# Differential attention: where, among the heads of the last batch, the back end and routing of the preceding batch run

**Trace summary.** The page is one execution under the profiler, slowest core; times in us unless marked ns, Lnnn a source line. Parts: engine busy times, 40 slices in busy tenths (PEclk is TensorE's granted clock), DMA queues, the critical chain, the costliest instruction groups (busy, mean ns, idle before and its releaser), DMA issues. The chain is left out here.

```text
span 878.8 us, 13890 instructions
## 1 busy us (share of the span) xinstructions
PE 636.0 (72%) x3477; PEld 451.1 (51%) x3478; DVE 555.9 (63%) x1589; ACT 387.1 (44%) x1190; POOL 331.5 (38%) x414
## 2 busy tenths in 40 slices
PE   4879999568788888820779888888774208999940
PEld 1336667457677777610555444454343106877830
DVE  3667765676566566538547999898995404544538
ACT  2544443252233333310347998697872003444520
POOL 2000110015777777730232132165364552555530
PEclk9999999757898989975896999899997557999975
DMA  9999200023777873354999900002021216999847
GB/s 304 304 361 343 92 0 1 4 70 94 232 237 241 245 211 124 102 238 193 252 299 203 209 14 1 1 27 98 9 108 61 101 68 207 340 350 346 283 174 308
DMA packets 150813, 150.63 MB, mean 171 GB/s; under 512 B 20215, under 2 KB 140206, under 8 KB 148707
## 3 DMA queue, kind: packets, MB, share of 16 engines
q1 hardware_dynamic: 138466, 113.70, 43.6%
q0 software_dynamic: 12288, 36.27, 12.1%
HBM read 94.25 MB, written 57.48 MB: 173 GB/s over the span
## 5 line engine op out<-in xcount | busy, mean ns | idle before, releaser
L1876 ACT ACTIVATE diff_prob<-diff_p_s,diff_neg_max 128x256 f32<-128x256 f32 x256 | 118.6, 497 | 1.3 <-DVE diff_neg_max L2007 1.3
L867 POOL DMA_INDIRECT moe_xg<-xn_rows,moe_row x64 | 69.4, 1085 | 60.9 <-issue 56.7
L1299 POOL DMA_INDIRECT plane_rows<-moe_y,moe_plane x64 | 62.2, 972 | 67.8 <-ACT moe_y L1373 46.2
L2007 DVE TENSOR_REDUCE diff_neg_max<-diff_p_s 128x4 f32<-128x1024 f32 x64 | 77.9, 1218 | 5.7 <-PE diff_p_s L1716 5.7
L956 PE MATMUL moe_bank<-all_ring,moe_xgT 128*128 (+1 forms) x256 | 78.4, 433 | 0.0
L884 POOL DMA_INDIRECT plane_rows<-moe_y,moe_add_row x64 | 66.1, 1033 | 31.5 <-issue 14.8
L1740 PE MATMUL diff_p_o<-diff_mixT,diff_v_pad 128*32 128x256 f32 x256 | 73.1, 412 | 6.4 <-ACT diff_mixT L1885 6.3
L1597 POOL DMA_INDIRECT slot_rows<-diff_rows,diff_slot x64 | 63.2, 987 | 29.5 <-issue 24.1
L1323 PE MATMUL moe_bank<-all_ring,moe_xgT 128*128 128x256 f32 x256 | 67.8, 388 | 0.2 <-SPq L1248 0.2
L1037 ACT ACTIVATE moe_act_g<-moe_bank 128x128 f32<-128x128 f32 x64 | 17.7, 277 | 108.7 <-PE moe_bank L956 107.7
L395 PE MATMUL gla_pa<-gla_xnT,gla_wqk_head 128*128 128x512 f32 x128 | 58.4, 599 | 6.8 <-DVE gla_ks L655 5.0
(11 more groups left out here) (290 smaller groups left out, 1472.9 us busy)
## 6 DMA issues: line engine op xcount, KB each, us to landing
all_ring<-in_L_ffn_w_gate_dram SPq DMA_DIRECT2D x128, 128.0 KB
all_ring<-in_L_ffn_w_up_dram SPq DMA_DIRECT2D x128, 128.0 KB
all_ring<-in_L_ffn_w_down_dram SPq DMA_DIRECT2D x32, 512.0 KB
plane_rows<-all_zero SPq DMA_DIRECT2D x16, 1024.0 KB, 10.9
moe_ranks<-plane_rows SPq DMA_DIRECT2D x16, 1024.0 KB, 7.0
moe_xg<-slot_rows SPq DMA_DIRECT2D x32, 329.0 KB, 6.6
slot_rows<-all_zero SPq DMA_DIRECT2D x8, 1024.0 KB, 13.5
slot_rows<-all_zero SPq DMA_DIRECT2D x8, 292.0 KB, 13.9
```

Source lines behind the costliest of these rows:

```text
L867: pool.indirect_dma_start(xg[k][:, :], None, table[:, :], bass.IndirectOffsetOnAxis(ap=row[k // FIN][:, k % FIN:k % FIN + 1], axis=0), bou ...
L1299: pool.indirect_dma_start(planes[:, :], bass.IndirectOffsetOnAxis(ap=plane[e // FIN % 4][:, e % FIN:e % FIN + 1], axis=0), y[e % NY][:, :] ...
L1876: act.activation(prob[h % 2][:, t, i, :], p_s[h % 2][:, i, t, :], ACT.Exp, bias=neg_max[h % 2][:, 2 * i + t:2 * i + t + 1], accum_out=sums ...
L2007: dve.tensor_reduce(neg_max[h % 2][:, :], p_s[h % 2].rearrange("p a b s -> p (a b) s"), AX_X, ALU.max, negate=True).then_inc(s.max_ready, 1)
```

**Timings so far.**

- time, median of 3 runs: 878.02 us (874.49 to 881.76)
- profiled execution: its own time / span: 881.04 us / 878.8 us
- granted TensorE clock, mean: 0.863
- busy, share of span: PE 72%, DVE 63%, ACT 44%, POOL 38%
- last 16 scatters of the attention begin / first load of the last mixture: 697.28 us / about 725.6 us

**Reference program.**

```python
x = L0_attn_a_hidden_states                      # (4, 256, 256) float32
x = x + _L0_attn_a_ref(_layernorm(x), ...)       # gated linear attention
x = x + _L0_ffn_ref(_layernorm(x), ...)          # mixture of experts
x = x + _L0_attn_b_ref(_layernorm(x), ...)       # differential attention
x = x + _L0_ffn_ref(_layernorm(x), ...)          # mixture of experts, same weights

def _L0_attn_b_ref(x, Wq, Wk, Wv, Wo, ...):      # H = 16, HD = 8
    q, k = rope(x @ Wq.T), rope(x @ Wk.T)        # b, t, H, 2, HD each
    p1 = softmax(q1 . k1 * scale); p2 = softmax(q2 . k2 * scale)
    attn = p1 @ v - lam * (p2 @ v)
    attn = attn * rsqrt(mean(attn ** 2) + EPS) * gamma * (1 - LAMBDA_INIT)
    return attn @ Wo.T

def _moe(x, gate_w, w_gate, w_up, w_down):       # E = 64, K = 8, C = 128, F = 128
    probs = softmax(x2 @ gate_w.T)
    top_w, top_i = top_k(probs, K)
    flat_e = top_i.reshape(-1)
    onehot = one_hot(flat_e, E)
    pos = sum(cumsum(onehot, axis=0) * onehot, axis=-1) - 1
    valid = pos < C
    loc = flat_e * C + minimum(pos, C - 1)
    xg = zeros((E * C + 1, d)).at[where(valid, loc, E * C)].set(x2[tok])
    h = silu(xg @ w_gate) * (xg @ w_up)
    y = (h @ w_down)[loc] * where(valid, flat_w, 0)
    return zeros((T, d)).at[tok].add(y)
```

**Change tried.** Steps of the back end get a table of heads each. For batches 1 and 2 the table holds the heads of before. During the heads of batch 3 the back end of batch 2 runs two to four heads earlier: the norm of the outputs at head 6 for 8, the projection at 8 for 10, the norm and the rows both at head 9 for 11 and 12, the choice at 12 for 15. The places, the exponentials of the routing and the keys of batch 2, which stood behind the last head, come at head 13, its weights at 14. POOL does the three Newton steps of the root in one go at head 5 and numbers the tokens at head 12. Its scatters of batch 1 end at head 12, and four scatters of batch 2 come at heads 14 and 15, which leaves 12 behind the last head.

```diff
--- before.py
+++ after.py
@@ -56,6 +56,12 @@
 PIECES_FROM = 1
 TABLE_PARTS = 8
 SCATTERS = {2: 1, 8: 2, 9: 2, 10: 2, 11: 1, 12: 2, 13: 2, 14: 2, 15: 2}
+LAST_SCATTERS = {2: 2, 4: 1, 6: 2, 7: 2, 8: 2, 9: 2, 10: 2, 11: 2, 12: 1}
+OWN_SCATTERS = {14: 2, 15: 2}
+BACK_STEPS = dict(sums=4, norm_o=8, turn_o=9, copy_oT=10, project=10, add=10, norm=11, rows=12, turn_x=13, copy_xT=14,
+                  logits=14, copy_logits=15, choose=15)
+LAST_STEPS = dict(sums=4, norm_o=6, turn_o=7, copy_oT=8, project=8, add=8, norm=9, rows=9, turn_x=10, copy_xT=11,
+                  logits=11, copy_logits=12, choose=12, exps=13, places=13, keys=13, weights=14)
 XPAIRS = 8
 BACK, NEWTON = 3, 3
 FIRST_SPLIT = (2, 3)
@@ -1537,6 +1543,10 @@
             high = out[:, :, 0, :]
             return high.unsqueeze(2).to_broadcast([P, 2 * GROUP, 2, HD]), low, src.unsqueeze(2).to_broadcast([P, 2 * GROUP, 2, HD])
 
+        def at(b, name):
+
+            return (LAST_STEPS if b == BATCH - 1 else BACK_STEPS).get(name)
+
         with nc.Block() as block:
 
             @block.sync
@@ -1617,14 +1627,22 @@
                         if b > 0:
                             if h in (BACK, BACK + 1):
                                 weigh_outputs(b - 1, h - BACK)
-                            if BACK + 2 <= h < BACK + 2 + NEWTON:
+                            if BACK + 2 <= h < BACK + 2 + NEWTON and b < BATCH - 1:
                                 root_of_squares(b - 1, h - BACK - 2)
-                            if h == AH - 1:
+                            if h == BACK + 2 and b == BATCH - 1:
+                                for i in range(NEWTON):
+                                    root_of_squares(b - 1, i)
+                            if h == (AH - 4 if b == BATCH - 1 else AH - 1):
                                 number_tokens(b - 1)
                         if b > 1:
-                            first = sum(SCATTERS.get(k, 0) for k in range(h))
-                            for k in range(first, first + SCATTERS.get(h, 0)):
+                            table = LAST_SCATTERS if b == BATCH - 1 else SCATTERS
+                            first = sum(table.get(k, 0) for k in range(h))
+                            for k in range(first, first + table.get(h, 0)):
                                 place_rows(b - 2, k)
+                        if b == BATCH - 1:
+                            first = sum(OWN_SCATTERS.get(k, 0) for k in range(h))
+                            for k in range(first, first + OWN_SCATTERS.get(h, 0)):
+                                place_rows(b - 1, k)
 
                 pool.memset(v_pad[:, :, :, :, :], 0.0).then_inc(s.v_zero, 1)
                 for n in range(NT):
@@ -1636,7 +1654,7 @@
                     steps(b)
                 for t in range(2):
                     weigh_outputs(BATCH - 1, t)
-                for k in range(2 * TOPK):
+                for k in range(sum(OWN_SCATTERS.values()), 2 * TOPK):
                     place_rows(BATCH - 2, k)
                 number_tokens(BATCH - 1)
                 for k in range(2 * TOPK):
@@ -1820,14 +1838,16 @@
                         if b > 0:
                             if h == 2:
                                 turn_outputs(b - 1)
-                            if h == 9:
+                            if h == at(b, "turn_o"):
                                 turn_o(b - 1)
-                            if h == 10:
+                            if h == at(b, "project"):
                                 project_o(b - 1)
-                            if h == 13:
+                            if h == at(b, "turn_x"):
                                 turn_x(b - 1)
-                            if h == 14:
+                            if h == at(b, "logits"):
                                 logits_of(b - 1)
+                            if h == at(b, "places"):
+                                places_of(b - 1)
 
                 scores_of(0, 0)
                 pe.wait_ge(s.turn_step, 3 * NT)
@@ -1840,7 +1860,6 @@
                 turn_mix(BATCH - 1, AH - 1)
                 values_of(BATCH - 1, AH - 2)
                 values_of(BATCH - 1, AH - 1)
-                places_of(BATCH - 2)
                 turn_outputs(BATCH - 1)
                 turn_o(BATCH - 1)
                 project_o(BATCH - 1)
@@ -1926,12 +1945,14 @@
                         if b > 0:
                             if h == 1:
                                 copy_outputs(b - 1)
-                            if h == 10:
+                            if h == at(b, "copy_oT"):
                                 copy_oT(b - 1)
-                            if h == 14:
+                            if h == at(b, "copy_xT"):
                                 copy_xT(b - 1)
-                            if h == 15:
+                            if h == at(b, "copy_logits"):
                                 copy_logits(b - 1)
+                            if h == at(b, "exps"):
+                                route_exps(b - 1)
                         n = AH * b + h
                         if n >= 1:
                             copy_mix(*divmod(n - 1, AH))
@@ -1948,7 +1969,6 @@
                 for b in range(BATCH):
                     sequence(b)
                 copy_mix(BATCH - 1, AH - 1)
-                route_exps(BATCH - 2)
                 copy_outputs(BATCH - 1)
                 squares_of(BATCH - 1)
                 copy_oT(BATCH - 1)
@@ -2159,18 +2179,22 @@
                         if b > 0:
                             if h == 2:
                                 outputs_of(b - 1)
-                            if h == 4:
+                            if h == at(b, "sums"):
                                 sums_of(b - 1)
-                            if h == 8:
+                            if h == at(b, "norm_o"):
                                 norm_outputs(b - 1)
-                            if h == 10:
+                            if h == at(b, "add"):
                                 add_outputs(b - 1)
-                            if h == 11:
+                            if h == at(b, "norm"):
                                 norm_of(b - 1)
-                            if h == 12:
+                            if h == at(b, "rows"):
                                 rows_of(b - 1)
-                            if h == 15:
+                            if h == at(b, "choose"):
                                 choose(b - 1)
+                            if h == at(b, "keys"):
+                                keys_of(b - 1)
+                            if h == at(b, "weights"):
+                                weights_of(b - 1)
                         if h in SPLIT_STEPS and b + 1 < BATCH:
                             split_upper(b + 1, SPLIT_STEPS.index(h))
 
@@ -2179,8 +2203,6 @@
                 for b in range(BATCH):
                     sequence(b)
                 keep_inverses(BATCH - 1)
-                keys_of(BATCH - 2)
-                weights_of(BATCH - 2)
                 outputs_of(BATCH - 1)
                 sums_of(BATCH - 1)
                 norm_outputs(BATCH - 1)
```

**Effect.** The edit hardly moved the run time (+0.46%).

The changed kernel takes 883.35 us (878.96 to 887.78 over 22 runs); the kernel before, run beside it, 879.41 us (874.49 to 888.47 over 22 runs). The ratio is 1.0046, 95% interval 1.0027 to 1.0065: the change makes the kernel slower by 3.9 us by the medians, and by 2.4 to 5.7 us by the interval.

A forecast was written before the change was run, and what follows sets the result against it. DVE was taken to set the pace until the last head, then batch 3's serial back end. 2.4 us later last mix minus 1.2 us gained behind it, less some slack, gave about +0.8 us: 878.8 us, range 874.8 to 882.3.

The forecast's parts named there:

- POOL's scatters are off the path: Behind the last head: POOL sat idle 5.35 us until batch 3's weights came, so the four moved scatters are worth nothing.
- Work on DVE ahead of the last mix: Among the heads: choosing (1.2 us) plus keys and weights (2.4 us) add 3.6 us; the last mix ends about 2.4 us later.
- 0.4 us of slack: DVE in the last two heads, which have no maxima: some slack, lowering the sum of 1.2 us to about +0.8 us.
- 1.2 us gained behind the last mix: Behind the last head: without batch 2's keys and weights on DVE, batch 3's outputs start about 1.2 us sooner.
- The stop behind the rows of batch 2: DVE's 2.49 us wait at head 15 moves to heads 10 to 12 and becomes 1.3 us; 1.2 us come back.
- The strongest way to a faster kernel: Batch 2's routing fits wholly in DVE's waits, PE and ACT not standing still near the end: some 3 us gained, 875 us.

**Why the prediction was wrong.**

The direction was right and the size was not: +0.8 us was forecast (878.8 us, range 874.8 to 882.3, from a median before of 878.02 over three runs), and +3.9 us came (883.35 against 879.41 over 22 runs each). Of the 4.5 us between 878.8 and 883.35, 1.4 are the median of before, which is higher over more runs; the other 3.1 are the change. The largest of its parts is one step: a gain of 1.2 us behind the last head was counted on, and 0.2 us more were paid there, a miss of 1.4 us. The work ahead of it cost 0.7 us more than forecast, the back end of batch 3 came out 0.1 us shorter, and 1.2 us are found in no stretch of the traces. With the missing 1.4 us the time would have been about 881.9 us, inside the range; but so it would with the median of before at 878.02, so that the size of the miss is in part the small sample behind that median.

**Main cause.** In the last batch (batch 3) the choice, keys and weights of the preceding batch (batch 2) now stand in DVE's queue ahead of the last mix (the step in which DVE joins the two softmaxes of head 15), and the last mix ends 2.7 us later (49.75 us from head 0 to its end, for 47.07). What was to be gained behind it, 1.3 us, was eaten by PE at half its clock, and the outputs of the last batch start 5.51 us after the last mix for 5.29; with PE kept at its full clock by added transposes they started 3.99 us after it. Everything behind hangs on these outputs in a chain of fixed length (27.4 us to the weights, 21.0 us of scatters, 8.2 us to the next part), so that of the 2.9 us 2.75 arrive at the last mixture.

**POOL's scatters are off the path: right.** The prediction gave the moved scatters no worth. Before the change POOL already waited 5.35 us for the last weights with all 16 scatters of the batch ahead in its queue; now it waits 9.01. With only the scatters put back as before, the stretches stayed (49.56 and 5.48 us for 49.75 and 5.51).

**Work on DVE ahead of the last mix: right in kind, too low in size.** Forecast were 3.6 us of work added, 1.2 of DVE's 2.49 us of waiting given back, 2.4 us net, less 0.4 us of slack: 2.0 us. DVE's busy time from head 0 to the last mix grew from 42.6 to 46.1 us, and its waits behind the rows shrank from 2.49 to 0.65 + 0.79 = 1.44 us. The measured 2.7 us are near the 2.4. The 0.4 us of slack in the last two heads was taken off without a figure behind it, and it isn't there while the keys stand in head 13: DVE goes from the keys to the mixes of heads 14 and 15 without a wait. The parts don't add up one to one, though: with the routing put back behind the last head 1.5 of its 2.4 us came back, with the choice put back as well 0.4 of its 1.2, and 0.8 us stayed with the early back end. With less work on it DVE waits for ACT's exponentials instead (0.81 us ahead of the last mix with the routing put back, 0.56 and 0.91 us with the choice put back too).

**1.2 us gained behind the last mix: wrong, the largest miss.** Without the keys and weights behind the last head, the outputs of the last batch were to start 1.2 us sooner after the last mix; they start 0.2 us later. The 1.2 us were worked out from durations of the kernel before, where PE ran at its full clock behind the last mix: 0.66 us for the last turn and 1.91 for the last values. In the changed kernel they take 1.12 and 2.98. PE's timeline, the kernel before first, then the changed one:

```profile
663.72 0.66 PE L1727 MATMUL diff_p_t<-all_cf,diff_mix 128*128 128x128 f32 x4 [1.49 <-DVE diff_mix L2028]
664.31 1.91 PE L1740 MATMUL diff_p_o<-diff_mixT,diff_v_pad 128*32 128x256 f32 x8
```

```profile
665.33 1.12 PE L1745 MATMUL diff_p_t<-all_cf,diff_mix 128*128 128x128 f32 x4 [1.22 <-DVE diff_mix L2048]
666.38 2.98 PE L1758 MATMUL diff_p_o<-diff_mixT,diff_v_pad 128*32 128x256 f32 x8
```

Busy time of each engine and granted clock in stretches of 2 us, the kernel before first, then the changed one:

```profile
core 0: us, PE busy (x) PEld busy (x) DVE busy (x) ACT busy (x) POOL busy (x), PEclk, DMA share, GB/s
660.00:662.00 2.00, 2.00 (x14) 1.30 (x13) 0.00 (x0) 2.00 (x8) 0.00 (x0) 1.00 0.16 54
662.00:664.00 2.00, 0.52 (x6) 0.28 (x4) 1.58 (x7) 0.94 (x4) 0.00 (x0) 1.00 0.00 0
664.00:666.00 2.00, 2.00 (x12) 0.93 (x10) 0.90 (x7) 1.25 (x5) 0.00 (x0) 1.00 0.00 0
```

```profile
core 0: us, PE busy (x) PEld busy (x) DVE busy (x) ACT busy (x) POOL busy (x), PEclk, DMA share, GB/s
660.00:662.00 2.00, 1.29 (x7) 0.36 (x5) 1.86 (x9) 2.00 (x8) 0.00 (x0) 1.00 0.01 4
662.00:664.00 2.00, 0.55 (x4) 0.42 (x4) 1.89 (x9) 0.70 (x4) 0.00 (x0) 1.00 0.00 0
664.00:666.00 2.00, 0.78 (x4) 0.67 (x4) 1.30 (x5) 0.60 (x1) 0.97 (x1) 0.79 0.03 8
666.00:668.00 2.00, 2.00 (x7) 0.76 (x6) 0.00 (x0) 0.60 (x1) 1.60 (x2) 0.50 0.43 163
```

Before, PE was busy for 2.00, 0.52, 2.00 us of each 2 us from 660 to 666, and the clock stayed at 1.00. It was still working off what had piled up behind the rows of batch 2, and had one wait, of 1.49 us. In the changed kernel it was busy for 1.29, 0.55 and 0.78 us: the pile is worked off heads earlier, and since the keys and weights stand ahead of the last two mixes on DVE, PE waits 1.47 and then 1.22 us for them. The clock fell to half (2.4 to 1.2 GHz) in the third of these stretches, just before the last turn began. It did so in all three profiles with this order of work and nothing added on PE, one of them with the scatters as before, and in none of the three with the routing behind the last head, in all of which the last turn and values took 0.66 and 1.91 us. With the early back end kept and only the routing put back, PE had waits of 0.69 and 1.51 us there and the clock stayed at 1.00. With transposes of no use added in PE's waits for the last two mixes it stayed at 1.00, and the outputs started 3.99 us after the last mix: 5.29 - 3.99 = 1.3 us, about the gain that was forecast. The Trainium skill, page "TensorE: Matmul & The Clock Gate", section "What's actually happening", says that "the default state is throttled, and activity releases the throttle". The rows above agree: what fell was PE's activity, and the clock after it.

**The stop behind the rows of batch 2: right in size, in part by luck.** The prediction put 1.3 us for what stays of DVE's wait, without a figure behind it, and gave the standstill of PE and ACT as its cause; 1.44 us at heads 11 and 12 were measured. PE waits 3.27 us for the rows there and then works at half its clock: turn, values and turn of the mix take 1.10, 1.92 and 0.92 us. With 22 transposes added in that wait too they took 0.66, 1.05 and 0.66 us, both waits of DVE went, and the last mix came 1.6 us sooner after the rows (15.73 us for 17.30), though PE could turn the rows no sooner after they were written. So it was the clock behind the stop that cost DVE the time, and not the stop alone. With PE kept busy in both places the heads and the way to the outputs took 52.18 us, against 52.36 before the change: with PE kept at its full clock there, the new order costs nothing and gains next to nothing. The kernel before works at half clock behind its rows too (1.11 us for the turn and 1.92 for the values), and was not tried with PE kept busy, so this does not compare the two orders at the same clock.

**The strongest way to a faster kernel** was that the routing fits into DVE's waits. It doesn't: the routing is 2.4 us of work on DVE, the wait it was to fill was 2.49 us long at head 15 and is now two of 0.65 and 0.79 us at heads 11 and 12, ahead of the routing.

What stays open: the interval of the ratio reaches from 2.4 to 5.7 us and the trace accounts for 2.75. Whether the mean cost is higher, for instance because half clocks further up in the heads come more often in the changed kernel, a few profiles can't tell. That the clock falls behind the last mix rests on three profiles of three; for the other timed runs it is not shown. The 1.5 and 1.6 us that PE's full clock gives back are read from one trace each. The timed runs don't show them: with PE kept busy the ratios to the kernel before were 1.0017 and 1.0011, each within 0.3 to 0.4%, and with only the scatters put back, at the same half clock as in the changed kernel, it was 1.0017 as well.

**What to carry to other kernels.**

Moving work from behind a loop into its last rounds pays only if the engine that takes it has waits to fill there, or if the work held up more behind the loop than it will ahead of it. Here neither was so. Behind the last head the 2.4 us of keys and weights ran in part while the last mix was still on its way through PE and ACT, and taking them away was worth 1.3 us at best; ahead of the last mix DVE had no wait left for them, and with the choice they moved that mix by 2.7 us. And a gain worked out from durations in a stretch where each engine waits for the one before it has a condition: that TensorE's clock stays what it was. Whoever spreads the last instructions of a busy stretch further apart should look at the granted clock there, stretch by stretch, and at what PE did just before.

**What the runs showed of the hardware.**

In the changed kernel the granted clock fell after three short waits of PE, of 0.69, 1.47 and 1.22 us, with 1.05 us of work between the first two and 0.65 us between the last two. Fourteen transposes of 128x128, 1.9 us of PE time in the last two waits, kept it at full speed, and the outputs came 1.5 us sooner after the last mix.

In the middle of the heads, with the same instructions in the same order, one execution ran for about 10 us at half the clock and its heads took 3.8 us more; another, at half the clock for about 6 us of its heads, took 0.7 us more. Falls of this kind are one source of the spread of the runs (874 to 888 us); how much of it they make up is not shown.
